# Graph attention layer, edge phase: one register load of 18 tile numbers per turn on VectorE and one of 16 on TensorE, behind the turn's first operations

### Which function is being tuned?

```python
xl = (x @ W).reshape(n, H, C)                      # H = 8 heads of C = 32
logits = leaky_relu(a_src[src] + a_dst[dst], 0.2)
ex = exp(logits - seg_max[dst])
denom = segment_sum(ex, dst)
msgs = xl[src] * (ex / denom[dst])[:, :, None]
out = segment_sum(msgs, dst)                       # into 6,250 nodes
```

### Which lines change?

On DVE the two loads of 8 words per turn, each ahead of a quad's first scaling, become one load of 18 words per turn (16 in the very first), behind the first scaling of quad 0. The two words more are those of the quad before the turn. The load of the fifth quad's 4 words moves into the quad before it. On PE the two loads of 8 words, each ahead of a quad's first two sums, become one load of 16 words behind the first two sums of quad 0. `tiles_of` emits one call that loads n words of `pair_tile` into registers.

```diff
--- before.py
+++ after.py
@@ -1198,36 +1198,37 @@
 
             def turn(i, kind, j, shift, special, last=False):
 
-
+                tiles = parted_tiles = None
                 for p, u in enumerate(slots(special, last)):
                     q = quad(i, shift, special, last, p)
                     first = kind == "self loops" and p == 0
-                    if u in (0, 2):
-                        at = 0 if first else 2
-                        tiles = tiles_of(DVE, 0 if first else i * (4 * U) + (4 * u - 2))
-                        held, own = tiles[0:2], tiles[at:at + 2]
-                    elif u == U:
-                        apart_tiles = tiles_of(DVE, q.column, 4)
-                        held, own = tiles[at + 2:at + 4], apart_tiles[0:2]
-                    else:
-                        held = apart_tiles[2:4] if special and u == 3 else tiles[at + 2:at + 4]
-                        own = tiles[at + 4:at + 6]
 
                     def add_last(m):
                         if not first:
                             add(q.number - 1, m, held[m - 2])
 
                     def between(n):
+                        nonlocal parted_tiles
                         if n == 0:
                             add_last(2)
                         elif n == 1:
                             add_last(3)
                             scale(q, 1)
                         else:
+                            if u == 2 and special:
+                                parted_tiles = tiles_of(DVE, quad(i, shift, special, last, p + 1).column, 4)
                             add(q.number, 0, own[0])
 
                     dve.wait_ge(s_exp, q.number + 1)
                     scale(q, 0)
+                    if u == 0:
+                        at = 0 if first else 2
+                        tiles = tiles_of(DVE, i * (4 * U) - at, 16 + at)
+                    if u == U:
+                        held, own = tiles[at + 10:at + 12], parted_tiles[0:2]
+                    else:
+                        held = parted_tiles[2:4] if special and u == 3 else tiles[max(at + 4 * u - 2, 0):at + 4 * u]
+                        own = tiles[at + 4 * u:at + 4 * u + 2]
                     if ahead(last, p, 1):
                         edge_logits(quad(i, shift, special, last, p + 1), between)
                     else:
@@ -1376,18 +1377,17 @@
             def turn(i, kind, j, shift, special, last=False):
                 for p, u in enumerate(slots(special, last)):
                     q = quad(i, shift, special, last, p)
+                    for m in range(2):
+                        sums(q, m)
                     if ahead(last, p, 2):
                         after = quad(i, shift, special, last, p + 2)
                         if after.slot == U:
                             after_tiles = tiles_of(PE, after.column, 4)
-                        elif after.slot % 2 == 0:
-                            tiles = tiles_of(PE, after.column)
-                            after_tiles = tiles[0:4]
                         else:
-                            after_tiles = tiles[4:8]
-                    for m in range(2):
-                        sums(q, m)
-                    if ahead(last, p, 2):
+                            if u == 0:
+                                tiles = tiles_of(PE, after.column, 16)
+                            at = 4 * ((after.slot + 2) % U)
+                            after_tiles = tiles[at:at + 4]
                         pe.wait_ge(s_scaled, q.number * 2 + 2)
                         node_rows(after, after_tiles)
                     for m in range(2, 4):
```

### What did one profiled run look like?

One profiled execution on the slowest core, in us unless ns is written; L12 is line 12 of the kernel. 1 busy time (PEld: TensorE's weight loads), 2 busy tenths in 40 slices (PEclk: granted clock), 3 DMA queues, 4 the chain that ended last, 5 costly groups with the idle time before them and its releaser, 6 DMA issues. The chain is left out here.

```text
span 2520.9 us, 62615 instructions
## 1 busy us (share of the span) xinstructions
PE 2170.9 (86%) x12255; PEld 1753.2 (70%) x12256; DVE 1779.6 (71%) x5258; ACT 1509.7 (60%) x4517; POOL 1667.6 (66%) x1813
## 2 busy tenths in 40 slices
PE   5889999889889888988888898889888884589998
PEld 5666666666667666777777777667666662579997
DVE  7676766767677777766666666777777778855665
ACT  4656766767565655566666666665666562255553
POOL 5667777777776767777777777777777775532220
PEclk9789999999998998899999999998999996589999
DMA  6434444444443434343334344444444440010001
GB/s 188 127 104 123 123 122 122 125 126 122 113 110 102 110 102 109 107 108 109 108 106 111 104 110 110 126 122 118 120 122 120 122 119 24 1 43 15 30 16 44
DMA packets 124404, 254.73 MB, mean 101 GB/s; under 512 B 33418, under 2 KB 73639, under 8 KB 124200
## 3 DMA queue, kind: packets, MB, share of 16 engines
q0 software_dynamic: 75200, 211.53, 30.9%
q1 hardware_dynamic: 35440, 27.99, 3.8%
q10 hardware_dynamic: 13560, 13.07, 1.7%
HBM read 239.45 MB, written 13.02 MB: 100 GB/s over the span
## 5 line engine op out<-in xcount | busy, mean ns | idle before, releaser
L831 POOL DMA_INDIRECT ed_rows<-xl_dram,ed_idx x1564 | 1484.6, 949 | 522.4 <-issue 442.7
L1360 PE MATMUL bank<-ed_rows,ed_hot 128*128 128x264 f32 x3224 | 1025.8, 439 | 217.7 <-DVE acc L1167 214.2
L1360 PEld LDWEIGHTS bank<-ed_rows,ed_hot 128*128 128x128 f32 x3224 | 564.6, 203 | 419.1 <-DVE acc L1167 257.0
L1167 DVE TENSOR_TENSOR acc<-acc,bank 128x264 f32 x1612 | 688.4, 427 | 177.6 <-PE bank L1360 127.4
L1161 DVE TENSOR_TENSOR ed_rows<-ed_rows,bank 128x512 f32<-128x512 f32 (+1 forms) x806 | 543.9, 675 | 334.3 <-issue 254.9
L948 ACT COPY ed_hotT<-bank 128x512 f32<-128x512 f32 x403 | 236.2, 586 | 640.9 <-PE bank L1331 633.7
L961 ACT ACTIVATE ed_apart<-iota_row,dst_loc 128x128 f32<-128x128 f32 x1612 | 515.3, 394 | 3.6
L1349 PEld LDWEIGHTS bank<-node_logit,ed_hotT 128*128 128x128 f32 x3224 | 411.8, 197 | 126.2 <-issue 118.6
L1349 PE MATMUL bank<-node_logit,ed_hotT 128*128 x3224 | 429.8, 266 | 5.1 <-DVE ed_rows L1161 0.4
L1331 PE MATMUL bank<-ident,ed_hot 128*128 128x128 f32 x1612 | 272.5, 297 | 13.7 <-ACT ed_hot L965 13.6
L1331 PEld LDWEIGHTS bank<-ident,ed_hot 128*128 128x128 f32 x1612 | 222.9, 155 | 79.8 <-ACT ed_hot L965 25.8
(11 more groups left out here) (266 smaller groups left out, 1920.2 us busy)
## 6 DMA issues: line engine op xcount, KB each, us to landing
ed_rows<-xl_dram SPq DMA_DIRECT2D x3072, 1.0 KB
ed_rows<-xl_dram,ed_idx POOLq DMA_INDIRECT x1564
ed_key_exp<-in_x ACTq DMA_DIRECT2D x47, 256.0 KB
xl_dram<-acc SPq DMA_DIRECT2D x6, 924.0 KB
out<-ex_res SPq DMA_DIRECT2D x6, 896.0 KB
fr_xin<-in_x SPq DMA_DIRECT2D x5, 896.0 KB, 7.3
ex_w_in<-in_L_ffn_W SPq DMA_DIRECT2D x2, 512.0 KB, 4.0
ex_res<-in_L_ffn_W SPq DMA_DIRECT2D x2, 512.0 KB, 5.8
```

Source lines behind the costliest of these rows:

```text
L831: nc.gpsimd.indirect_dma_start(out=rows[:, m, :], out_offset=None, in_=xl_dram, in_offset=bass.IndirectOffsetOnAxis(ap=idx[:, m:m + 1], ax ...
L1167: V.tensor_tensor(into, into, bank[m % 2][:, 0:ROW], ALU.add).then_inc(s_added, 1)
L1360: nc.tensor.matmul(bank[m % 2][:, 0:ROW], hot[:, q.ring % U, m, :], rows_of(q)[:, row, :], start=True, stop=True).then_inc(s_sum, 1)
```

### How fast was the old version?

| | before |
|---|---|
| median of 3 executions | 2518.4 us (2517.37 to 2526.7) |
| the profiled execution | 2522.67 us, span 2520.9 us |
| granted TensorE clock, mean | 0.922 |
| busy over the span | PE 86%, weight loads 70%, DVE 71%, ScalarE 60%, GpSimd 66% |
| busy in 1000 to 1900 us (edge phase) | PE 797.03 us, DVE 630.60 us of 900 |

### What was predicted before the run?

It took the edge phase as bound by TensorE and VectorE handing quads to and fro, with register loads on the path. Per turn +1.8, +2.2 and -1.2 gave +2.8 us, in 97 turns 272 us: 2790 us, range 2610 to 2930.

### Did it help?

The kernel now needs 14.2% more time.

The kernel became slower: 2880.53 us (2879.82 to 2881.61) against 2521.43 us for the kernel before on the same chip, a ratio of 1.1424 with a 95% interval of 1.1395 to 1.1453. The forecast was 2790 us, 2610 to 2930.

The account below looks back on a forecast made before the run.

Parts of the forecast that it names:

- a load costs by the word: DVE's register loads in the edge phase: about 0.25 us per word with hardly a fixed part, so 4.4 us for 18.
- The rival: Register loads cost about the same whatever their length; about 2480 us; chance of faster by over 0.5% put at 0.14.
- the load still stands ahead of the add that PE waits for: First quad, behind DVE's scaling: the load precedes the add of the previous quad's third sum; PE idles 1.21 us for it.
- its new place saves 0.7 us: First quad on DVE: 0.7 us of the 2.5 us longer load runs beside the scaling.
- DVE's share: DVE's load per turn: +1.8 us at the first quad, less PE's wait of 1.2 us at the third.
- +1.8 us at the first quad: DVE's load there is 2.5 us longer, less 0.7 us that runs beside the scaling.
- 1.2 us won at the third: Third quad: PE's wait of 1.2 us goes in each turn.
- PE's share: PE's 16-word load, after its wait for DVE, less the sums beside it: 1.5 to 3.2 us per turn, say 2.2.

### Why was the prediction right, and which of its terms weren't?

**The main cause.** The edge phase runs in 98 turns of four quads (groups of 512 edges). In each turn PE's sums wait for VectorE's (DVE's) adds, and DVE's loads of tile numbers into registers stand ahead of those adds. The change joins DVE's two 8-word loads of a turn into one of 18. A load costs by the word, so nothing is saved, and PE stands idle for 3.2 us in one piece where it waited twice before, 0.67 and 1.40 us in the turn at 1500 us; with this wait its clock falls to half and the matmuls behind it run at half speed. Shown: with DVE's part alone the kernel takes 2830.56 us, 311 of the 359 us, and with DVE's joined load in the place of the first 8-word load, ahead of the scaling, 2836.92 us. Filler in PE's wait (transposes whose results nobody reads), with the loads as they are, brings 2880.53 down to 2702.6 us, and on the kernel without the change the same filler costs 20 us. So about 178 us of the 359 are the clock, and about as much is waiting. The pages say the same: PE's busy time grew by 184.3 us, and its idle time by 172.8 us, of which 124.6 us stand in front of the sums that wait for DVE's adds.

**That a load costs by the word was right.** The prediction read it from two distances on DVE in the trace before, 1.93 us with 8 words and 0.94 us with 4, and estimated 4.4 us for 18. The reading was a rough one, as the shorter distance held a further operation and no idle time. The change measured 4.41 us from DVE's scaling of the rows to its next logit operation, with the load between them. With 8 words in the same place that distance is 2.21 us, and with 18 words ahead of the scaling the distance from the last add was 4.69 us against 2.51: 0.22 us a word both times. The rival, a price per load whatever its length, with 2480 us, fell. The Trainium skill, "Runtime: NRT & Kernel Launch", section "Instruction fetch mechanics", puts a TENSOR_LOAD of the registers that the runtime loads at about 200 ns per register even in bulk. DVE's 0.22 us, for words from SBUF, is near that figure; PE's at most 0.10 us a word is not.

**That the load still stands ahead of the add that PE waits for was right, that its new place saves 0.7 us was not.** The 18-word load takes 2830.56 us behind the scaling and 2836.92 us ahead of it, 6 us where 0.7 us in each of 97 turns would be 68 us. What the forecast left out is that a load ahead of the scaling can run beside the wait for ScalarE's weights: with only the loads of the kernel before moved behind their scalings, it took 2658.72 us, 139 us more. That this lost overlap makes the 139 us is argued from the trace, where the scaling then waits 0.66 us for ScalarE; a run that isolates it wasn't made.

**The size of DVE's share was wrong.** The forecast was +1.8 us at the first quad, less 1.2 us won at the third, 0.6 us a turn or 58 us in 97 turns. DVE's part measured 311 us. The 1.8 us are in the trace (3.11 us before from the last add to the first logit operation, 4.90 us after, 1520.30 to 1525.20). The larger part of what was missing is the clock, which the prediction didn't mention although the profile before showed it at 0.922: with DVE's part alone PE's busy time grew by 180.0 us for the same matmuls. The waiting was put too low as well: PE's idle time grew by 133.9 us in that run, over twice the 58 us. The 1.2 us at the third quad were read from one turn; in another, at 1500 us, PE had waited only 0.67 us there, so less could be won back. Behind the long wait the clock is 0.50 for some 9 us of a 23.55 us turn. The Trainium skill, "TensorE: Matmul & The Clock Gate", section "Part 1: The HAM clock gate", says that an idle array falls back to half its clock and that activity releases it again; the trace agrees (0.50 from 1502 to 1510 us, 1.00 from 1512 us).

**The size of PE's share was wrong the other way.** PE's 16-word load, now behind the wait, was put at 2.2 us a turn, 213 us, with DVE's price per word as the upper end. PE's part alone cost 88 us, 0.9 us a turn, and 50 us on top of DVE's part, where the slower sums in front of the load cover more of it: PE's idle time in front of the operations behind the load was 80.4 us with PE's part alone, 34.4 us in the whole change, and 72.4 us in the whole change with the filler that holds the clock. Sixteen words on PE take at most 1.6 us, 0.10 us each.

So the direction and the price of a word on DVE were understood, but that the total of 272 us came within a quarter of the 359 us, and the range held it, was in good part luck: a term for PE's load that was far too large stood in for the clock, which was missing, and for a wait that was too small.

### What carries over to other kernels?

Price a register load from SBUF by its words, on the engine that does it, and place it where that engine waits anyway; joining loads pays only if there is a fixed cost to save, and two loads of different length between the same two operations tell whether there is. Where TensorE is the bottleneck, ask of every wait not only how long it is in sum but how long in one piece: here one wait of 3.2 us instead of two short ones cost about as much by the clock (178 us) as by the longer waiting. To see whether a slow clock is on the path, fill the wait with matmuls whose results nobody reads, and put the same filler on the kernel without the wait as a control.

### What did the runs show of the hardware that wasn't expected?

- A word costs about 0.22 us on DVE (4.41 us with 18, 2.21 us with 8) and at most 0.10 us on PE (1.6 us with 16), from the same tensor in SBUF.
- With one PE wait of 3.2 to 3.4 us the granted clock was 0.50 for some 9 us of work (four matmuls of the sums 2.13 us instead of 1.06). Behind a wait of 1.41 us in the kernel before it was at 0.50 and then 0.68 for about 4 us, and behind 0.79 us of idle time left by the filler it stayed at 1.00, four matmuls taking 1.28 us.
- The load's price on PE depended on the clock: its 16 words left 80.4 us of idle time in front of the node rows with PE's part alone (mean clock 0.902) and 34.4 us in the whole change (0.831), where the sums in front ran at half clock in many turns.
